# Block sums of two weight matrices in another order on GpSimd, stored and reloaded by SP's queue

### What does this kernel compute?

```python
def reference(L0_attn_x, L0_attn_w_q, L0_attn_w_k, L0_attn_w_v, L0_ffn_W1, L0_ffn_b1, L0_ffn_W2, L0_ffn_b2):
    def _L0_attn_ref(x, w_q, w_k, w_v):
        q = jnp.einsum('btk,kd->btd', x, w_q)
        k = jnp.einsum('btk,kd->btd', x, w_k)
        v = jnp.einsum('btk,kd->btd', x, w_v)
        gamma = 1.0 / jnp.sqrt(jnp.float32(D))
        causal = jnp.tril(jnp.ones((T, T), dtype=bool))
        scores = jnp.einsum('bqd,bkd->bqk', q, k) * gamma
        scores = jnp.where(causal[None, :, :], scores, -jnp.inf)
        return jnp.einsum('bqt,btd->bqd', jax.nn.softmax(scores, axis=-1), v)

    def _L0_ffn_ref(x, W1, b1, W2, b2):
        def _quantize(W):
            gamma = jnp.mean(jnp.abs(W))
            return jnp.clip(jnp.round(W / (gamma + EPS)), -1.0, 1.0)
        h = jax.nn.relu(jnp.einsum('bsd,fd->bsf', x, _quantize(W1)) + b1)
        return jnp.einsum('bsf,df->bsd', h, _quantize(W2)) + b2

    x = L0_attn_x    # 16 x 2048 x 1024, float32; D = 1024, hidden size 4096
    x = x + 0.5 * _L0_ffn_ref(_layernorm(x, axis=-1), L0_ffn_W1, L0_ffn_b1, L0_ffn_W2, L0_ffn_b2)
    x = x + _L0_attn_ref(_layernorm(x, axis=-1), L0_attn_w_q, L0_attn_w_k, L0_attn_w_v)
    x = x + 0.5 * _L0_ffn_ref(_layernorm(x, axis=-1), L0_ffn_W1, L0_ffn_b1, L0_ffn_W2, L0_ffn_b2)
    return x
```

### What does the change do?

GpSimd's order was: b2 and its additions, the issue of the attention weights' loads, the eight groups of W1 sums, the four W2 products. It now makes two W1 groups first, behind FA 0's first feed-forward product; then the b2 work, the weights' issues, a third W1 group, two W2 products (`sides`), the five other W1 groups, and the two other W2 products. The stores of all sums and the reloads of W1 groups move from GpSimd's own queue to SP's, in SP's start-up part (`sums_out`, `sides_out`). W1 sums have four buffers instead of two (two of them in xa); the buffer of the W2 sums moves from slot 3 to slot 10 of big, and its wait for `fullA[3]` at 14 goes. The first loads of w2s (`load_entry`) move from FA 1's pass to `first_loads`.

```diff
--- before.py
+++ after.py
@@ -60,6 +60,8 @@
 SLOT = [13, 14, 15, 12] + FREED
 W1_SLOT = {j: FREED[j // 4 * 3 + j % 4 - 1] for j in range(16) if j % 4}
 MAGIC = 1.5 * 2 ** 23
+SUM_ORDER = [5, 6, 7, 0, 1, 2, 3, 4]
+SUM_SLOT = [SUM_ORDER[k % 3] % 3 for k in range(FS)]
 DVE_SUMS = (3, 7, 11, 15)
 
 
@@ -247,7 +249,7 @@
             o = (13 + (ENTRY["AT", c] + h) % 3) * 4096
         return big_bf[:, o + ci * 512:o + (ci + 1) * 512]
 
-    tb2 = big_f8[:, 3 * 8192:4 * 8192].rearrange("p (a d) -> p a d", a=2)
+    tb2 = big_f8[:, 10 * 8192:11 * 8192].rearrange("p (a d) -> p a d", a=2)
 
     def W2B_(j, k, piece):
         return W2Q_(2 * j + piece)[:, k * 4096:(k + 1) * 4096]
@@ -296,7 +298,13 @@
 
     xa = SB("xa", [128, 4096], F16)
     xa_bf = xa.bitcast(BF16)
+    xa_f8 = xa.bitcast(FP8)
     XT = (xa, big_h[:, XB0:XB0 + 4096])
+
+    def sum_buffer(k):
+        if k % 4 < 2:
+            return tb[:, k % 4]
+        return xa_f8[:, (k % 4 - 2) * 4096:(k % 4 - 1) * 4096]
 
     def xt_(kind, th, d):
 
@@ -355,7 +363,7 @@
     dO = [SEM(f"dO{i}") for i in range(8)]
     dF = [SEM(f"dF{i}") for i in range(21)]
     dW1 = [[SEM(f"dW1{i}_{g}") for g in range(4)] for i in range(2)]
-    dTS = [SEM(f"dTS{i}") for i in range(2)]
+    dTS = [SEM(f"dTS{i}") for i in range(4)]
     g_w1 = SEM("g_w1")
     dWr = SEM("dWr")
     v_id = SEM("v_id")
@@ -494,19 +502,39 @@
 
             e.wait_ge(s_abs, 32 - len(DVE_SUMS))
             e.dma_start(out=b2h[:], in_=b2r).then_inc(dB2, 16)
+            def sums_out(k):
+
+                e.wait_ge(g_w1, 4 * (k + 1))
+                e.dma_start(out=w1q[SUM_ORDER[k]], in_=sum_buffer(k)).then_inc(dTS[k % 4], 16)
+                if k + 3 < FS:
+                    fs = SUM_ORDER[k + 3]
+                    e.wait_ge(dS1[fs % 3], 16 * len([f for f in range(FS) if f % 3 == fs % 3]))
+                    e.dma_start(out=W1_(SUM_SLOT[k]), in_=w1b[fs]).then_inc(dRL[k % 3], 16)
+
+            def sides_out(n, at):
+
+                e.wait_ge(g_t, 2 * (n + 1))
+                e.dma_start(out=w2s[PRODUCTS.index(at)], in_=tb2.rearrange("p a d -> p (a d)")).then_inc(dTB, 16)
+
+            sums_out(0)
+            sums_out(1)
             e.wait_ge(s_q, 16 + 5)
             for i in range(UT):
                 load_x(1, i)
+            sums_out(2)
             e.wait_ge(s_q, 32)
-
             for j, k, at in ((0, 0, "A11"), (1, 0, "A12"), (1, 1, "S4")):
                 for piece in range(2):
                     e.dma_start(out=w2s[PRODUCTS.index(at), :, piece * 4096:(piece + 1) * 4096],
                                 in_=W2B_(j, k, piece)).then_inc(dB, 16)
-            for i in range(2):
-                e.wait_ge(dTS[i], 16 * FS // 2)
-            for i in range(3):
-                e.wait_ge(dS1[i], 16 * len([f for f in range(FS) if f % 3 == i]))
+            sides_out(0, "S3")
+            sides_out(1, "S1")
+            for k in range(3, FS):
+                sums_out(k)
+            sides_out(2, "S2")
+            sides_out(3, "A22")
+            for i in range(4):
+                e.wait_ge(dTS[i], 16 * FS // 4)
             for g in range(4):
                 load_w1(0, g)
 
@@ -534,12 +562,6 @@
                 e.dma_start(out=to[:, 5120:6144], in_=w1q[fs, :, 3072:4096]).then_inc(sem, 16)
                 e.dma_start(out=to[:, 6144:7168], in_=w1b[fs, :, 3072:4096]).then_inc(sem, 16)
 
-        def first_entries():
-
-            e.wait_ge(dTB, 64)
-            for n in range(3):
-                load_entry(n)
-
         def hooks(kind, c):
             if kind == "FA":
                 return ("LN3", c - 1) if c > 0 else None
@@ -551,6 +573,9 @@
             e.wait_ge(g_t, 4)
             for g in range(4):
                 load_w1(1, g)
+            e.wait_ge(dTB, 64)
+            for n in range(3):
+                load_entry(n)
 
         def ffn1(kind, c):
             if kind == "FA" and c == 0:
@@ -565,8 +590,6 @@
                     e.wait_ge(fullY[b] if name == "P3" else fullA[b], u)
                     if n < PASSES * FS:
                         load_w1(n, PIECE_END[name])
-                if n == 4 and name == "P7":
-                    first_entries()
                 if norm and name == "P7" and q % 2 == 1:
                     ln_write(*norm, q // 2)
 
@@ -1470,8 +1493,27 @@
                 e.wait_ge(v_xm, LN[which, c] + i + 1)
                 e.tensor_tensor(X_(c, i), X_(c, i), b2h[:], ALU.add).then_inc(g_b2, 1)
 
+        def w1_sums(k):
+
+            if k == 0:
+                e.wait_ge(fullA[3], FC // 4)
+            if k >= 3:
+                e.wait_ge(dRL[k % 3], 16 * (k // 3))
+            if k >= 4:
+                e.wait_ge(dTS[k % 4], 16 * (k // 4))
+            f0, f1 = W1_(SUM_SLOT[k])[:, 0:2048], W1_(SUM_SLOT[k])[:, 2048:4096]
+            s2, s1, s3_, s4 = [sum_buffer(k)[:, m * 1024:(m + 1) * 1024] for m in range(4)]
+            e.tensor_tensor(s1, f1[:, 0:1024], f1[:, 1024:2048], ALU.add, saturate=False).then_inc(g_w1, 1)
+            e.tensor_tensor(s3_, f0[:, 0:1024], f1[:, 0:1024], ALU.subtract, saturate=False).then_inc(g_w1, 1)
+            e.wait_ge(g_w1, 4 * k + 1)
+            e.tensor_tensor(s2, s1, f0[:, 0:1024], ALU.subtract, saturate=False).then_inc(g_w1, 1)
+            e.wait_ge(g_w1, 4 * k + 3)
+            e.tensor_tensor(s4, f0[:, 1024:2048], s2, ALU.subtract, saturate=False).then_inc(g_w1, 1)
+
         e.memset(mag_t[:], -MAGIC)
         e.memset(eps_t[:], EPS_LN).then_inc(g_h, 1)
+        w1_sums(0)
+        w1_sums(1)
         e.wait_ge(dB2, 16)
         e.tensor_scalar(b2h[:], b2h[:], 0.5, None, ALU.mult).then_inc(g_h, 1)
         e.wait_ge(g_h, 2)
@@ -1484,52 +1526,25 @@
         for dh in range(2):
             e.dma_start(out=wv_d[dh], in_=wv[dh]).then_inc(dGV, 16)
 
-        order = [5, 6, 7, 0, 1, 2, 3, 4]
-        slots = [fs % 3 for fs in order[:3]]
-
-        def reload(k):
-
-            fs, s = order[k], slots[k % 3]
-            e.wait_ge(dS1[fs % 3], 16 * (fs // 3 + 1))
-            e.dma_start(out=W1_(s), in_=w1b[fs]).then_inc(dRL[s], 16)
-
-        loads = [0, 0, 0]
-        e.wait_ge(fullA[3], FC // 4)
-        for k, fs in enumerate(order):
-            w = slots[k % 3]
-            if k >= 3:
-                loads[w] += 1
-                e.wait_ge(dRL[w], 16 * loads[w])
-            if k >= 2:
-                e.wait_ge(dTS[k % 2], 16 * (k // 2))
-            f0, f1 = W1_(w)[:, 0:2048], W1_(w)[:, 2048:4096]
-            s2, s1, s3_, s4 = [tb[:, k % 2, m * 1024:(m + 1) * 1024] for m in range(4)]
-            e.tensor_tensor(s3_, f0[:, 0:1024], f1[:, 0:1024], ALU.subtract, saturate=False).then_inc(g_w1, 1)
-            e.tensor_tensor(s1, f1[:, 0:1024], f1[:, 1024:2048], ALU.add, saturate=False).then_inc(g_w1, 1)
-            e.wait_ge(g_w1, 4 * k + 2)
-            e.tensor_tensor(s2, s1, f0[:, 0:1024], ALU.subtract, saturate=False).then_inc(g_w1, 1)
-            e.wait_ge(g_w1, 4 * k + 3)
-            e.tensor_tensor(s4, f0[:, 1024:2048], s2, ALU.subtract, saturate=False).then_inc(g_w1, 1)
-            e.wait_ge(g_w1, 4 * k + 4)
-            e.dma_start(out=w1q[fs], in_=tb[:, k % 2]).then_inc(dTS[k % 2], 16)
-            if k + 3 < FS:
-                reload(k + 3)
-
+        w1_sums(2)
         e.wait_ge(s_q, 32)
-        e.wait_ge(fullA[3], 14)
-        n = 0
-        for at, plus, minus in (("S3", (1, 1), (0, 1)), ("S1", (0, 1), (0, 0)), ("S2", (1, 1), None),
-                                ("A22", (1, 0), None)):
+
+        def sides(n, plus, minus):
             if n > 0:
                 e.wait_ge(dTB, 16 * n)
             for piece in range(2):
                 x1 = W2B_(*minus, piece) if minus else tb2[:, piece]
                 e.tensor_tensor(tb2[:, piece], W2B_(*plus, piece), x1, ALU.subtract, saturate=False
                                 ).then_inc(g_t, 1)
-            n += 1
-            e.wait_ge(g_t, 2 * n)
-            e.dma_start(out=w2s[PRODUCTS.index(at)], in_=tb2.rearrange("p a d -> p (a d)")
-                        ).then_inc(dTB, 16)
+
+        sides(0, (1, 1), (0, 1))
+        sides(1, (0, 1), (0, 0))
+        for k in range(3, FS):
+            w1_sums(k)
+        e.wait_ge(g_t, 4)
+        sides(2, (1, 1), None)
+        e.wait_ge(g_t, 6)
+        sides(3, (1, 0), None)
         for kind, c in ORDER:
             if kind == "AT" and c + 1 < NU:
                 add_b2("LN1", c + 1)
```

### What did one profiled run look like?

The page is one execution under the profiler, slowest core; times in us unless marked ns, Lnnn a source line. Parts: engine busy times, 40 slices in busy tenths (PEclk is TensorE's granted clock), DMA queues, the critical chain, the costliest instruction groups (busy, mean ns, idle before and its releaser), DMA issues.

```text
span 2323.6 us, 39573 instructions; the slowest of 8 cores (2314.8 to 2323.6 us)
## 1 busy us (share of the span) xinstructions
PE 2116.5 (91%) x13300; PEld 1288.4 (55%) x13300; DVE 1319.6 (57%) x2053; ACT 653.5 (28%) x1481; POOL 294.8 (13%) x133
## 2 busy tenths in 40 slices
PE   0789466999999999999999998999999999999979
PEld 0334135574657448564576647574657447574464
DVE  2663368474766467474474657474765457473543
ACT  4872023130414024131242214040324024040240
POOL 0043975000100011000010011000100011000100
PEclk9999778999999999999999999999999999999989
DMA  9959345565565635674365655565565644564143
GB/s 308 297 149 189 124 145 177 168 181 171 144 177 166 202 105 146 179 181 158 82 159 174 177 182 146 177 167 186 143 175 158 183 137 136 174 171 138 51 119 109
DMA packets 182689, 378.14 MB, mean 163 GB/s; under 512 B 16928, under 2 KB 123552, under 8 KB 161952
## 3 DMA queue, kind: packets, MB, share of 16 engines
q1 hardware_dynamic: 178656, 356.06, 52.6%
q0 software_dynamic: 2976, 17.30, 3.3%
q10 hardware_dynamic: 864, 2.24, 0.4%
HBM read 326.25 MB, written 57.67 MB: 165 GB/s over the span
## 4 chain that ended last, share of the span: by engine, by line
PE 70%; DMA 11%; DVE 5%; issue 5%; POOL 4%; ACT 2%; SPq 2%; DVEq 0%; ACTq 0%; POOLq 0%
PE pA L816 22%; PE pA L736 18%; PE pY L816 9%; PE pY L736 8%; PE pA L847 5%; PE pY L863 3%; DMA w1q<-s 2%; PE pA L713 2%; ACT s L1358 2%; PE pA L895 2%; DMA big<-w1t 1%; PE pY L895 1%; DMA rg<-w1b 1%; POOL big L1527 1%; DMA out<-big 1%
## 5 line engine op out<-in xcount | busy, mean ns | idle before, releaser
L816 PE MATMUL pA<-big,hb 128*128 128x512 fp8e4 x2400 | 525.8, 379 | 0.9 <-DVE x L1158 0.9
L1358 ACT ACTIVATE s<-pA,b_sb 128x256 f32<-128x256 f32 x720 | 302.3, 471 | 740.3 <-PE pA L736 723.2
L816 PEld LDWEIGHTS pA<-big,hb 128*128 128x128 bf16 x2400 | 234.6, 98 | 278.4 <-issue 2.6
L1100 DVE TENSOR_TENSOR hb<-pY,s 128x512 bf16<-128x512 f32 x240 | 164.7, 686 | 172.6 <-ACT s L1358 75.8
L736 PE MATMUL pA<-rg 128*128 128x256 f16 x1920 | 238.5, 275 | 15.2 <-ACT s L1358 15.2
L736 PEld LDWEIGHTS pA<-rg 128*128 128x128 fp8e4 x1920 | 186.1, 98 | 51.1 <-issue 24.8
L736 PE MATMUL pA<-big,rg 128*128 128x256 f16 x1536 | 182.4, 274 | 21.8 <-DMA big<-lnx 16.2
L1471 POOL TENSOR_TENSOR big<-big,b2h 128x1024 f32<-128x1024 f32 x32 | 74.9, 2346 | 956.0 <-DVE xm L972 956.0
L1103 DVE TENSOR_SCALAR hb<-hb 128x512 bf16<-128x512 bf16 x360 | 169.3, 470 | 38.9 <-DVE hb L1100 0.9
L736 PE MATMUL pA<-xa,rg 128*128 128x256 f16 x1344 | 161.8, 277 | 16.0 <-DMA xa<-lnx 10.4
L736 PEld LDWEIGHTS pA<-big,rg 128*128 128x128 fp8e4 x1536 | 150.1, 98 | 45.2 <-issue 25.5
(11 more groups left out here) (126 smaller groups left out, 2399.4 us busy)
## 6 DMA issues: line engine op xcount, KB each, us to landing
big<-w2s SPq DMA_DIRECT2D x105, 1024.0 KB, 5.5
rg<-w1b SPq DMA_DIRECT2D x360, 128.0 KB, 3.9
rg<-w1q SPq DMA_DIRECT2D x120, 384.0 KB, 3.8
big<-w2t SPq DMA_DIRECT2D x16, 1024.0 KB, 9.9
rg<-w1q SPq DMA_DIRECT2D x120, 128.0 KB, 2.6
lnx<-ym SPq DMA_DIRECT2D x60, 256.0 KB, 2.3
big<-wv_d SPq DMA_DIRECT2D x14, 1024.0 KB, 6.1
big<-w1t SPq DMA_DIRECT2D x12, 1024.0 KB, 28.3
```

The costliest lines, as they stand in the source:

```text
L816: m = e.matmul(ps[b][:], lhs[:, fc, :], W2S_(n % 3, fc), start=(fc == 0 and name in OPENS), stop=(fc == 15), skip_group_check=True)
L1100: e.tensor_tensor(h, ps[b][:].rearrange("p (s t) -> p s t", s=2), extra, ALU.add).then_inc(free[b], 1)
L1358: m = e.activation(dst[:, s], pA[b][:, s * 256:(s + 1) * 256], func, bias=b1_sb[:, fc:fc + 1])
```

### How fast was the old version?

| what | value |
|---|---|
| time, median of 3 (lowest, highest) | 2323.68 us (2322.65, 2531.39) |
| profiled execution: its own time, its span | 2325.16 us, 2323.6 us |
| spans of the 8 cores | 2314.8 to 2323.6 us |
| TensorE matmul busy | 2116.5 us (91%) |
| VectorE, ScalarE, GpSimd busy | 1319.6, 653.5, 294.8 us |
| share of GpSimd in the chain that ended last | 4% |
| share of DMA in that chain | 11% |

### Did it help?

Run time went up by 1.5%.

| what | before | after |
|---|---|---|
| time, median of 4 (lowest, highest) | 2323.16 us (2319.36, 2531.39) | 2360.67 us (2347.36, 2493.55) |
| profiled execution: its own time, its span | 2325.16, 2323.6 us | 2347.36, 2345.8 us |
| TensorE matmul busy | 2116.5 us | 2110.1 us |
| GpSimd busy | 294.8 us | 292.1 us |

The ratio of after to before is 1.0153, with a 95% interval of 1.0106 to 1.0200: 1.5% slower, some 35 us.

What follows compares the result with a forecast made beforehand. Until about 402 us one chain bounds: GpSimd's sums, SP, VectorE's turned rows, TensorE's second feed-forward pass. Rows near 355 plus 50 gave 405 against 402, nearly nothing: 2325 us, 8 in 10 between 2305 and 2342.

Steps and rivals of the forecast that it cites:

- this path: Start-up: SP also waits for all four W2 products; GpSimd ends near 325, VectorE resumes near 334, TensorE has rows near 355.
- two terms of the sum: The first W2 pair's store landing at 225 to 240 us, and the second feed-forward pass taking about 50 instead of 79.
- The step that failed first: GpSimd's second W2 pair waits for the first pair's store, expected at 225 to 240 us for a buffer wanted at 205.
- The terms as they were added: GpSimd's work to 289 with no wait, one wait for the store, 4 to 5 us for the last store: end near 325.
- the terms ahead of the wait: GpSimd's work from 142 us until it wants the first W2 pair's buffer again, put at 205.
- as the prediction itself assumed: The attention weights' loads start about 13 us later, with the first W2 pair's store queued behind 3 MB of stores.
- The second step that failed: TensorE's second feed-forward pass, with GpSimd done, should take about 50 instead of 79 us; another 7.9 us go too.
- rows at 355: TensorE has its rows for the second feed-forward pass near 355 us, after VectorE resumes near 334 (+41).
- The rival that the prediction named: First pair's store lands near 275, weight loads delay the keys' product: about 2372 us; slower by over 2% had chance 0.03.

### Why was the prediction wrong?

It said 2325 us, with nearly nothing in the end; the kernel took 2360.67 us, 1.5% more than before, outside the range of 2305 to 2342 us. It forecast no change, and there was one.

**The main cause: SP, whose queue is in program order, leaves its start-up 51 us later (at 337.8 instead of 286.4 us on the core profiled), because it now waits there for GpSimd's last two W2 products as well.** Of the 51 us these two products with the store between them are 34 (303.4 to 337.2 us); most of the rest is that the W1 sums end later, at 303.4 instead of 282.6, with two W2 products and a wait for the first one's store ahead of most of them. Behind SP's wait stand the writes of VectorE's turned rows, for which VectorE and then TensorE wait. In the traces VectorE resumes at 346 instead of 290 us and TensorE's second feed-forward pass starts at 367 instead of 312 (medians of the cores); from that pass come 30 us back. With the last two products' stores issued by GpSimd again, and the first loads of these products behind them as before, the ratio to the kernel before fell from 1.0153 to 1.0012; and one added wait that held SP in the kernel before until the last W2 product was made took its time to 2357 and 2368 us, from 2321 to 2330. The prediction had named this path; what it had wrong is two terms of the sum.

**The step that failed first: when the first W2 product's store lands.** It was put at 225 to 240 us; 233, in the middle, with the 91.5 us of work behind it, gives a GpSimd done at 325. (The terms as they were added, 289 and 28 us of wait from 205 to 233 and 4 to 5, give only 321 to 322; the terms ahead of the wait come to 201, not 205.) The store landed at 247 on the core profiled, and over the cores GpSimd could take up its buffer again between 240 and 254 us. Behind that point the sum was right: from 247.5 to GpSimd's end it took 89.7 us. So the lateness of GpSimd, 337 against 325, is the landing of this one store, for which GpSimd idled 40.9 us. It also orders the cores: the one that resumed at 240.1 started its first W2 product on TensorE at 414.2, the ones at 251 to 254 at 429. Moving the store ahead of 3 MB of other stores brought it forward by 15 us and the ratio down to 1.0079; the other 26 us stayed, with the DMA engines busy at a share of 0.99, where such a store alone lands in 4 us. The trace of the kernel after shows what held it: from 207 to 225 us GpSimd's queue, with the converting loads of the attention weights, and SP's queue had 131 and 127 packets, but 2.38 and 0.45 MB, and 109.2% and 8.5% of the engines' time. SP's queue moved almost nothing until those loads were through, near 225 us, and then its 3 MB and this store in 22 us. The page "DMA: Bandwidth & Descriptors" of the Trainium skill (section "Queues, rings and completion order") says that a DMA engine takes turns between its queues and consumes one queue's descriptors in their order. The 15 us gained by going ahead of other stores agree with the order, and the equal numbers of packets agree with the turns, though no run took the weights' loads away.

The trace of the kernel before had a number for the term: there SP's six stores of the same 3 MB (L504, core 7) were issued at 175.7 to 179.0 us beside the same loads.

```profile
DMA to landing us min/median/max: 14.7/46.5/51.9
```

The slowest landed between 228 and 231 us. With the weights' loads 13 us later, as the prediction itself assumed, and the new store behind the 3 MB, an estimate from this row is 241 us or later, and not 233.

**What was left out ahead of it: GpSimd's early groups run beside VectorE's fourteen roundings of W2.** Sums that take 2.0 us alone took 2.98, the two groups 22.6 instead of 17 us, and the b2 work 16.9 instead of 15, so the attention weights' loads were issued at 179.5, 16.6 us later than before and not 13. The roundings took 40.2 instead of 23.1 us and TensorE came to the keys' product 7.7 us later. This last is no part of the loss, since TensorE then stood idle for 83 us. With the two groups put back behind the b2 work all of this was undone (22.9 us for the roundings), and the ratio fell to 1.0062, with the store landing 11 us earlier (medians). The Trainium skill, "SBUF — State Buffer", section "Who interferes with whom", states that VectorE in its two-port modes and GpSimd share a pair of ports by an exclusive lock, so that the later one waits for the whole instruction of the other. In the second feed-forward pass of the kernel before the trace agrees for one case: a VectorE operation that takes 0.29 us at its shortest took 6.77 us beside a GpSimd operation of 7.51 us. In another VectorE waited for more than one instruction: an operation of the same kind took 11.96 us, until the end of five GpSimd additions in a row of 2.3 us each.

**The second step that failed: what the pass gives back.** The idea was right: a pass that starts with GpSimd done is shorter. VectorE's 22 bf16 operations on the hidden values (hb) in it took 476 instead of 1950 ns each, the clock was 0.94 instead of 0.79, and from its rows to its first W2 product TensorE took 57 instead of 87 us (medians of the cores). But the sum said 50. On the profiled core it took 57.9, 50.9 of them busy: 5.7 are a wait for a W1 group whose load was issued behind three 1 MB loads of W2 products and took 10.3 us to land, a wait for which the sum had no term. A wait of 5.0 us stands also in the pass of the kernel before with SP held (on its slowest core, 2.4 us on the core profiled here), right behind the same three loads, which it issues later in the pass. So the new place of those loads is not needed for the wait; in the slower pass of the kernel before no such wait shows behind them.

**The account.** Forecast: rows at 355, plus 50, is 405 against 402.3, so 2.7 us more than before. Measured on the profiled core: rows at 365.9, plus 57.9, is 423.8. So 10.9 us more came from the late store and 7.9 from the pass, in all 21.5 of the 22.2 between the spans. The rival that the prediction named, the store near 275 and 2372 us, is the right mechanism at less than its size.

**What the change would be worth without the two waits.** With the first product's store ahead of the 3 MB and the last two products' stores off SP, the ratio to the kernel before was 0.9959 (0.9943 to 0.9975): 0.4% faster.

**What stays open.** The two other times of the kernel behind its ratio lie 11 and 16 us above the profiled execution. No trace shows them; that the store lands later still in them is likely by the spread over the cores, but only argued. Nor is the rest of the span constant: from the first W2 product to the end the cores took 1908 to 1930 us over all kernels. The kernel with only the last two products off SP and the one with SP held lie at the low end (1908 to 1913), for no reason found, and the median of the kernel before is 1920. This is why the medians of the spans differ by some microseconds, up to 12, from the shifts of the pass.

### What carries over to other kernels?

A queue that issues in program order makes everything behind a wait as late as that wait: before stores are moved to another queue, look at what stands behind them there, and which engine waits for it. A single buffer turns the landing time of a store into a wait of the engine that fills it; if it must be stored while the DMA engines are full, price it by what stores of that stretch took to land (40 us here), not by a quiet one (4 us). Work that two engines do side by side is not free when it moves to another stage: here two W1 groups cost VectorE 17 us in their new place, and a pass without the last W2 products beside it was 30 us shorter. The 17 us themselves cost no time, since TensorE had a longer wait behind them; what cost time was that the same work pushed back the issue of the weights' loads, and with them the store.

### What did the runs show of the hardware?

Three things were larger than expected. A 1 MB store with only one 0.5 MB reload still ahead of it in SP's queue took 26 us to land at a DMA share of 0.99, six times its quiet 4 us. In the same stretch the queue of the converting loads and SP's queue had nearly equal numbers of packets (131 and 127 from 207 to 225 us in the kernel after) but 109.2% and 8.5% of the engines' time: two queues that take equal turns do not get equal time when their packets differ. And GpSimd's short operations (2.0 us) in front of the b2 work slowed VectorE's fourteen f32 roundings from 1.65 to 2.87 us each on average (23.07 and 40.19 us in all; two more, with GpSimd idle, took 1.24 us each) and were themselves slowed to 2.98 us: both engines pay.
